# Every engine's step reordered with a quarter's distance, negatives found in VectorE's evictions, packed constants, projections made in gaps

## The diff under test

- The constants come as one packed transfer at the head of SyncE's queue instead of twelve small ones from ScalarE's; the first half of `xT` is read ahead of the fourth piece, and the GRUs' weights directly behind the second half.
- The projections are made in three parts: half of them between the third and fourth piece, eight blocks while VectorE builds the list, eight behind the list.
- GpSimd gathers `tab` and `adj` of two chunks (five before) ahead of the projections' store. `selfP` has a semaphore of its own and is waited for where the score is made.
- VectorE evicts quarters 0 and 2 by `min(x * 3e38, 1)`, and an added column of ones in the masked sums shows negative entries of these quarters; ScalarE evicts quarters 1 and 3 and passes over these alone.
- The sums under the masks trail the transposes by two quarters, `biased` by two chunks; attention starts a step later, with its units at other places in each engine's order.
- The denominators are summed into three columns beside the numerators; ScalarE copies both out, VectorE takes the reciprocal of three columns instead of 384, and TensorE spreads it back over the partitions by three fp32 matmuls (`spread`).

```diff
-            return q == QUARTERS - 1 or (q == 1 and c < CU)
+            return q % 2 == 1
...
+        arg_bank = lambda n: bank[ARG[n % 2]][:, 0:G3]
+        spread_bank = by_head(bank[TB[0]][:, 0:G3])
+        CU = last_of(0) + 3
+        A = {c: 2 * (c - CU) for c in range(CU, NC)}
+        B = {c: 2 * (c - CU) + 1 for c in range(CU, NC)}
...
+            nc.gpsimd.memset(P9[:, :, EC:ECN], 1.0).then_inc(s_set, 1)
...
+            sp.dma_start(cpack[:, :], d["cpack"]).then_inc(s_const, 16)
             own = d["ownr"].rearrange("(t p) j -> p t j", p=P)
-            for s in range(PIECES):
+
+            def piece(s):
                 sp.dma_start(prow[s], own[:, :, s * PJ:(s + 1) * PJ]).then_inc(piece_in[s], 16)
-            sp.dma_start(xT, d["xT"]).then_inc(s_xT, 16)
-            sp.dma_start(ownT[:, :], d["ownT"]).then_inc(s_hx, 16)
...
-                sp.wait_ge(s_p6e, 1)
-                sp.dma_start(p_dram.rearrange("(p t) k -> p (t k)", t=T), P6[:, :, :].rearrange("p t k -> p (t k)")).then_inc(s_pd, 16)
...
-                sp.wait_ge(tab_in[(NC - 1) % RB], 32 * ((NC - 1) // RB + 1))
...
+            def features(k):
+                sp.dma_start(xT[:, k * N // 2:(k + 1) * N // 2], d["xT"][:, k * N // 2:(k + 1) * N // 2]).then_inc(xT_in[k], 16)
+
+            piece(0)
+            piece(1)
+            piece(2)
+            features(0)
+            piece(3)
+            features(1)
+            sp.dma_start(opack[:, :], d["opack"]).then_inc(s_hx, 16)
+            sp.dma_start(lpack[:, :], d["lpack"]).then_inc(s_late, 16)
+
+            sp.wait_ge(s_p6e, 1)
+            sp.dma_start(p_dram.rearrange("(p t) k -> p (t k)", t=T), P6[:, :, :].rearrange("p t k -> p (t k)")).then_inc(s_pd, 16)
...
             def gather_self(c):
+                if c >= RB:
+                    pool.wait_ge(s_esp, c - RB + 1)
                 pool.indirect_dma_start(selfP[:, c, :], None, p_dram, bass.IndirectOffsetOnAxis(pidx[:, c:c + 1], axis=0),
-                                        bounds_check=last, oob_is_err=False).then_inc(tab_in[c % RB], 16)
+                                        bounds_check=last, oob_is_err=False).then_inc(self_in[c % RB], 16)
...
-            for c in range(RB):
+            for c in range(2):
                 gather_tab(c)
                 gather_rows(c)
             pool.wait_ge(s_pidx, 1)
             pool.wait_ge(s_pd, 16)
-            for c in range(RB):
-                gather_self(c)
-            for c in range(RB, NC):
+            gather_self(0)
+            gather_self(1)
+            for c in range(2, NC):
                 gather_tab(c)
                 gather_self(c)
                 gather_rows(c)
...
-                nc.vector.tensor_scalar(maskT[n % MR].rearrange("p b s -> p (b s)"), b16(n % 2), 0.0, None, ALU.is_gt).then_inc(s_evd, 1)
+                nc.vector.tensor_scalar(maskT[n % MR].rearrange("p b s -> p (b s)"), b16(n % 2), BIG, 1.0, ALU.mult, ALU.min).then_inc(s_evd, 1)
...
+                nc.vector.tensor_scalar(negcnt[:, c:c + 1], bank[EB][:, EC:ECN], 0.0, None, ALU.is_lt)
                 nc.vector.tensor_reduce(lin[:, c, :], bank[EB][:, 0:EC].rearrange("p (h v) -> p h v", v=PARTS), AX.X, ALU.add).then_inc(s_eread, 1)
+                dve.wait_ge(self_in[c % RB], 16 * (c // RB + 1))
+                dve.wait_ge(s_bias, c + 1)
                 dve.wait_ge(s_eread, c + 1)
-                dve.wait_ge(s_bias, c + 1)
-                return mark(nc.vector.tensor_tensor(full[:, c, :], lin[:, c, :], selfE[:, c, :], ALU.add))
+                return mark(nc.vector.scalar_tensor_tensor(full[:, c, :], selfP[:, c, 0:HEADS], dneg[:, c:c + 1], lin[:, c, :], ALU.mult, ALU.add))
...
-            def group_out(t):
-
-                dve.wait_ge(s_den, t + 1)
-                nc.vector.tensor_scalar(rden[:, :, :], by_head(den_bank(t)), 1e-30, None, ALU.max).then_inc(s_dread, 1)
+            def rates(t):
+
                 dve.wait_ge(s_dread, t + 1)
-                link(nc.vector.reciprocal(rden[:, :, :], rden[:, :, :]))
-                dve.wait_ge(s_num, UT * (t + 1))
-                nc.vector.tensor_tensor(NS[:, :, t * P:(t + 1) * P], by_head(bank[NSB][:, 0:G3]), rden[:, :, :], ALU.mult).then_inc(s_norm, 1)
+                link(nc.vector.tensor_scalar(den[:, t, :], den[:, t, :], 1e-30, None, ALU.max))
+                nc.vector.reciprocal(rden[:, t, :], den[:, t, :]).then_inc(s_rcp, 1)
+
+            def divided(t):
+
+                dve.wait_ge(s_raw, t + 1)
+                dve.wait_ge(s_spread, t + 1)
+                nc.vector.tensor_tensor(NS[:, :, t * P:(t + 1) * P], raw[t % 2][:, :, :], spread_bank, ALU.mult).then_inc(s_norm, 1)
...
-                if c:
-                    m = linear(c - 1)
                 if c - 1 in B:
                     weigh(B[c - 1])
                 if c:
+                    m = linear(c - 1)
                     m = leaky(c - 1, m)
                 if 0 < c < NC - 1:
...
-                if not on_act(c, 1):
-                    evict(c, 1)
-                if c:
...
-                    if c in A:
-                        weigh(A[c])
                     part(c - 1, 2, m)
                 evict(c, 2)
-                if c in A and ends(A[c]):
-                    group_out(unit(A[c])[0])
...
+                if c in A:
+                    weigh(A[c])
+                if c in group_at:
+                    rates(group_at[c])
+                if c - 1 in group_at:
+                    divided(group_at[c - 1])
...
-                nc.scalar.activation(dump[k], crow(c)[:, k * N // 2:(k + 1) * N // 2], ACT.Relu, scale=-1.0, accum_out=negrow[:, i:i + 1]).then_inc(s_nrow, 1)
+                nc.scalar.activation(dump[i % 2], crow(c)[:, q * QB * P:(q + 1) * QB * P], ACT.Relu, scale=-1.0, accum_out=negrow[:, i:i + 1]).then_inc(s_nrow, 1)
...
+            def group_out(t):
+
+                act.wait_ge(s_den, t + 1)
+                if t >= 2:
+                    act.wait_ge(s_norm, t - 1)
+                nc.scalar.activation(den[:, t, :], bank[NSB][:, G3:G3 + HEADS], ACT.Copy).then_inc(s_dread, 1)
+                nc.scalar.activation(raw[t % 2][:, :, :], by_head(bank[NSB][:, 0:G3]), ACT.Copy).then_inc(s_raw, 1)
+
             for c in range(NC):
+                evict(c, 1)
                 if c in A:
                     exps(A[c])
-                if on_act(c, 1):
-                    evict(c, 1)
-                check(c, 0)
+                check(c, 1)
+                if c in group_at:
+                    group_out(group_at[c])
+                evict(c, 3)
...
-                evict(c, 3)
...
-                check(c, 1)
+                check(c, 3)
...
-            pe.wait_ge(s_set, 7 + HEADS)
-            pe.wait_ge(s_diag, 1)
-            for s in range(PIECES):
...
-            pe.wait_ge(s_bconst, 6 + RT - 1)
+            def projections(first, last):
+
+                pe.wait_ge(s_ue, 1)
+                pe.wait_ge(xT_in[first // (T // 2)], 16)
+                for b in range(first, last):
+                    done = nc.tensor.matmul(bank[PB7][:, b * 2 * HEADS:(b + 1) * 2 * HEADS], xT[:, b * P:(b + 1) * P], U6[:, :], start=True, stop=True)
+                done.then_inc(s_p6, 1)
...
+            pe.wait_ge(s_diag, 1)
+            counts(0)
+            counts(1)
+            counts(2)
+            projections(0, T // 2)
+            counts(3)
...
+            projections(T // 2, T // 2 + 8)
...
-            pe.wait_ge(s_ue, 1)
-            pe.wait_ge(s_xT, 16)
-            for b in range(T):
-                last = nc.tensor.matmul(bank[PB7][:, b * 2 * HEADS:(b + 1) * 2 * HEADS], xT[:, b * P:(b + 1) * P], U6[:, :], start=True, stop=True)
-            last.then_inc(s_p6, 1)
-            pe.wait_ge(s_hx, 16 * NHX)
+            projections(T // 2 + 8, T)
...
-                    last = nc.tensor.matmul(bank[EB][:, 0:EC], maskT[(QUARTERS * c + q) % MR][:, b, :], P9[:, q * QB + b, :], start=(q == 0 and b == 0), stop=(q == QUARTERS - 1 and b == QB - 1))
+                    last = nc.tensor.matmul(bank[EB][:, 0:ECN], maskT[(QUARTERS * c + q) % MR][:, b, :], P9[:, q * QB + b, :], start=(q == 0 and b == 0), stop=(q == QUARTERS - 1 and b == QB - 1))
...
                     pe.wait_ge(s_mrow, t + 1)
-                    if n:
-                        pe.wait_ge(s_p, n)
-                elif u == 1:
-                    if t:
-                        pe.wait_ge(s_dread, t)
-                else:
+                if n >= 2:
                     pe.wait_ge(s_p, n - 1)
...
                 if u == 0 and t:
+                    pe.wait_ge(s_raw, t)
+                nc.tensor.matmul(bank[NSB][:, 0:G3], tabx(c), wgt[n % 2][:, :, :].rearrange("p h i -> p (h i)"), start=(u == 0), stop=(u == UT - 1)).then_inc(s_num, 1)
+                if u == UT - 1:
+                    pe.wait_ge(s_acc, accs(n))
+                    for h in range(HEADS):
```

(133 more changed lines are left out.)

169 lines of the change are left out of this document (73 added, 96 removed).

## The computation

```python
A = adj - diag(adj)
edge_output = gru(A @ x, x)                            # first set of weights
for W, a in heads:                                     # three heads
    hW = x @ W
    hp, hm = (A > 0) @ hW, (A < 0) @ hW
    e_plus  = leaky_relu(concat([hp, hm]) @ a)
    e_minus = leaky_relu(concat([hm, hp]) @ a)
    att = softmax(where(A > 0, e_plus, where(A < 0, e_minus, -9e15)), axis=1)
    edge_support += (att * A) @ hW
node_output = gru(edge_support / 3, x)                 # second set
out = layernorm(x + diag(adj)[:, None] * (edge_output + node_output))
```

## The kernel as it stood

| what | value |
|---|---|
| time, median of 3 runs | 308.76 us (308.13 to 310.17) |
| time of the profiled execution | 306.55 us |
| span of the profiled execution, slowest core | 304.7 us |
| PE (TensorE matmul) busy | 179.2 us (59%) |
| DVE (VectorE) busy | 124.5 us (41%) |
| ACT (ScalarE) busy | 122.0 us (40%) |
| POOL (GpSimd) busy | 55.4 us (18%) |
| list of nodes complete (last block of the list summed) | 44.9 us |
| first mask written by VectorE in the main loop | 89.1 us |
| last piece of the main loop's last chunk, about | 260 us |

### One profiled run, no edit

How to read it: one execution, slowest core, us unless ns; L and a number is a source line. 1 busy time by engine, 2 the same in 40 slices (tenths; PEclk the granted TensorE clock), 3 DMA queues, 4 the chain that set the end, 5 groups by cost and what they waited for, 6 DMA issues and landing times.

```text
span 304.7 us, 4034 instructions; the slowest of 8 cores (297.2 to 304.7 us)
## 1 busy us (share of the span) xinstructions
PE 179.2 (59%) x1537; PEld 126.6 (42%) x1537; DVE 124.5 (41%) x382; ACT 122.0 (40%) x158; POOL 55.4 (18%) x68
## 2 busy tenths in 40 slices
PE   0002649940027696678676776858576678988430
PEld 0002549820026464567554553435444345444420
DVE  0005170010045425553535345482635744595771
ACT  0002980050007746575944434346543436152240
POOL 9200107502333412333223121000000000000000
PEclk9999999999999999999655865596855869999795
DMA  7989924999602657326766174200000000000000
GB/s 197 313 281 311 351 87 145 303 308 327 243 21 54 231 230 285 114 73 263 287 234 226 67 286 132 110 2 0 3 0 1 2 0 0 0 2 1 0 17 25
DMA packets 9713, 42.14 MB, mean 138 GB/s; under 512 B 2699, under 2 KB 5271, under 8 KB 7929
## 3 DMA queue, kind: packets, MB, share of 16 engines
q0 software_dynamic: 3456, 28.90, 26.9%
q1 hardware_dynamic: 4624, 12.36, 12.6%
q10 hardware_dynamic: 1608, 0.57, 0.8%
HBM read 46.63 MB, written 0.36 MB: 154 GB/s over the span
## 4 chain that ended last, share of the span: by engine, by line
PE 41%; DVE 24%; DMA 19%; issue 6%; another core or an unknown queue 5%; ACT 1%; SPq 0%; DVEq 0%; POOLq 0%
PE psum L1048 13%; DMA arena<-in_ownr 11%; PE psum L1131 7%; DMA selfP<-p_rows,pidx 4%; DMA p_rows<-P 4%; DVE rden L705 3%; DVE arena L637 3%; PE psum L1122 2%; PE psum L1057 2%; DVE wgt L691 2%; DVE cmax L670 2%; PE psum L1073 2%; PE psum L1112 2%; PE psum L1091 2%
## 5 line engine op out<-in xcount | busy, mean ns | idle before, releaser
L637 DVE TENSOR_SCALAR arena<-psum 128x1024 bf16<-128x1024 bf16 x38 | 26.2, 691 | 77.0 <-PE psum L1048 77.0
L1048 PE MATMUL psum<-identb,arena 128*128 128x128 bf16 x480 | 56.7, 293 | 0.8 <-DVE P L611 0.8
L891 ACT ACTIVATE arena<-arena 128x2048 bf16<-128x2048 f32 x30 | 57.0, 1902 | 0.0
L900 ACT ACTIVATE arena<-psum 128x1024 bf16<-128x1024 bf16 x22 | 22.5, 1023 | 67.8 <-PE psum L1048 67.7
L1048 PEld LDWEIGHTS psum<-identb,arena 128*128 128x128 bf16 x480 | 43.9, 132 | 8.1 <-issue 3.9
L1057 PE MATMUL psum<-P,arena 128*128 128x9 bf16 x480 | 23.1, 172 | 31.7 <-DVE arena L637 25.1
L1131 PE MATMUL psum<-wgt,arena 128*128 128x384 f32 x48 | 28.8, 690 | 20.4 <-DVE wgt L691 17.4
L1057 PEld LDWEIGHTS psum<-P,arena 128*128 128x128 bf16 x480 | 21.1, 108 | 43.7 <-DVE arena L637 25.3
L507 POOL DMA_INDIRECT arena<-in_adj,gidx x15 | 15.0, 998 | 66.1 <-ACT arena L891 52.7
L917 ACT ACTIVATE arena<-psum 128x384 f32<-128x384 f32 x24 | 11.6, 489 | 38.0 <-PE psum L1112 37.7
L1009 PE MATMUL psum<-onesb,arena 128*128 128x1 bf16 x128 | 3.8, 165 | 30.0 <-DVE arena L558 28.5
(11 more groups left out here) (158 smaller groups left out, 256.9 us busy)
## 6 DMA issues: line engine op xcount, KB each, us to landing
arena<-in_ownr SPq DMA_DIRECT2D x4, 2048.0 KB, 22.3
arena<-in_xT SPq DMA_DIRECT2D x1, 2048.0 KB, 33.2
Wh<-in_Wh SPq DMA_DIRECT2D x2, 192.0 KB, 23.2
Wi<-in_Wi SPq DMA_DIRECT2D x2, 192.0 KB
ownT<-in_ownT SPq DMA_DIRECT2D x1, 256.0 KB, 23.9
ownx<-in_ownx SPq DMA_DIRECT2D x1, 256.0 KB
out<-arena SPq DMA_DIRECT2D x2, 128.0 KB, 1.8
arena<-in_tab,gidx POOLq DMA_INDIRECT x15, 6.9
```

The lines of the kernel that those rows point to most:

```text
L637: nc.vector.tensor_scalar(maskT[n % MR].rearrange("p b s -> p (b s)"), b16(n % 2), 0.0, None, ALU.is_gt).then_inc(s_evd, 1)
L891: nc.scalar.activation(dump[k], crow(c)[:, k * N // 2:(k + 1) * N // 2], ACT.Relu, scale=-1.0, accum_out=negrow[:, i:i + 1]).then_inc(s_nr ...
L900: nc.scalar.activation(maskT[n % MR].rearrange("p b s -> p (b s)"), b16(n % 2), ACT.Sign).then_inc(s_eva, 1)
L1048: last = nc.tensor.transpose(b16(n % 2)[:, b * P:(b + 1) * P], high(crow(c)[:, k * P:(k + 1) * P]), identb[:, :])
```

## On the chip

The edit saved 19.1% of the run time.

The changed kernel takes 249.94 us (median of 4 runs, 249.55 to 250.28) against 309.01 us: 0.8095 of the time before, with a 95% interval of 0.805 to 0.814.

What follows compares the result with a forecast made beforehand. The prediction took the way into the main loop, a chain with nearly every engine idle, and TensorE's waits in the loop's steps as the bounds. It summed 308.8 - 22 - 16 - 3 to about 268 us, range 254 to 287 us.

Steps and rivals of the forecast that it cites:

- the two places: The two stretches said to carry the change: the way into the main loop, and the loop's steps.
- the loop's term: Main loop: producer-consumer distance and less ScalarE work save about 1.2 us on each of some 13 steps, 16 us.
- The way to the other side: Main loop: denser matmuls sink the clock to 0.50, 13 steps cost 31 us, about 315 us; slower had chance 0.02.
- The lighter work: Main loop: less for ScalarE to do, counted with the quarter's distance in the 16 us, no size of its own.
- The way in: Up to the first score: projections moved earlier, shorter queues, masks not waiting; first score at about 71 us, 22 us earlier.
- 3 us for the reciprocals: Three reciprocals of 2.57 us go, some 4 us of them on the path, less the spreading's cost; 3 us taken off.

## Review

### Why the prediction was right in direction and wrong in size

The forecast was 268 us in a range from 254 to 287 us; measured were 249.94 us. The direction and the two places were right; the loop's term was a third of what came.

**The main cause** is the new order of the engines' work in the main loop. With the old order put back in TensorE, VectorE and ScalarE, and everything else left changed, the kernel took 308.03 us, where the changed kernel takes 249.94 us and the one before 309.01 us.

**The step that failed** is "about 1.2 us less on each of some 13 steps, 16 us in all". The loop, from VectorE's first score to its last, became 51.5 us shorter (161.3 to 109.8 us on the slowest core). The prediction saw TensorE wait 3.3 us of a 12.6 us step and counted a third of that as removable; it counted nothing off the busy 9.3 us, and the clock only as a danger. Both were wrong. In the last seven steps, those with attention in them, TensorE's idle time fell from 26.7 to 4.1 us, since what it had waited for, VectorE's weights (14.6 us) and split scores (10.0 us), are now asked for a quarter or more later. And its busy time there fell from 68.1 to 50.4 us, as the granted clock rose from a mean of 0.66 of full speed to 0.88. So of 40.3 us gained in these steps, 22.6 are idle time and 17.7 busy time. Most of the 17.7 go with the clock (busy time times clock is 44.9 and 44.4 us); an estimated 3 us are four matmuls of the weighted sums that now come behind the loop. The first seven steps gained the other 11.2 us, 6.3 of them idle time; how much the clock gave there is open, since its record and the matmuls' durations disagree in that stretch.

Why a place in the order weighs so much: TensorE takes its program in order, and while a weighted sum waits for its weights, the next quarter's transposes stand behind it, and with them the mask, the sums and the next score. The Trainium skill, "PSUM — Partial Sum Buffer", section "Engine vs sequencer instructions", says that matmuls start and complete in program order. The trace agrees: with the weighted sums and the scores' transpose alone moved forward again, the kernel took 276.46 us, and in its last seven steps, 74.9 us long, TensorE waited 10.8 us for weights, though the transposes behind didn't need them. With the sums under the masks alone moved back to one quarter behind their transposes it took 260.39 us.

**The way to the other side** was that denser matmuls let the clock sink to 0.50, for 315 us. The opposite happened. In the last seven steps of the kernel before, TensorE waited up to 1.5 us at a time for the split scores and up to 3.1 us for the weights, and the clock was 0.66; after, it stood idle 4.1 us in all seven and had 0.88 (on core 1, 2.1 us in 50.6 us, and 0.93). Ten spare matmuls a step put into one of the idle places of the kernel before made it 9 us faster (0.9729 of before, 0.9692 to 0.9765), and the matmuls that it had already took less time. So idle time costs by the clock too; that the clock's whole rise comes from the idle time removed is argued from these runs, not shown by one of its own. The Trainium skill, "TensorE: Matmul & The Clock Gate", section "HAM oscillation — how this bites in real kernels", tells of a kernel whose groups of matmuls are parted by waits for DMA: the clock falls in each wait, and the next group starts slowly. The trace agrees in the direction, with waits for VectorE of at most 3.1 us: 0.66 with them and 0.88 without.

**The lighter work** of ScalarE was counted together with the order. It is worth little: with its passes over whole rows put back, the kernel took about 254.4 us, 4 us more by the median and not clear of noise (245.02 to 257.33 us); with the lighter work kept and the order undone, the loop took 165.7 us, no less than before the change.

**The way in**, the stretch up to the first score, was right as a mechanism and too large for the core that counts. The first score was forecast at 71 us, 22 us earlier. Core 1 makes it at 71.6 us; the slowest core at 79.8 us, 14.1 us earlier, after 12.7 us in two waits whose releaser the profile doesn't name. The projections' store, which was to find fewer transfers ahead of it, is nearly as slow as it was: 11.08 us on core 1, 11.60 us before. With the old way in put back alone the kernel took 261.05 us, 11.1 us more.

**The tail**, the stretch behind the last score, had no term of its own. The prediction took off 3 us for the reciprocals, and they are cheap now, 0.18 us each where they took 2.57 us; what that alone brought was not tried. But the tail became 9.0 us longer: TensorE is busy 38.3 us there for 29.0 us, with 146 matmuls seen for 110 and a clock of 0.79 for 0.88. Attention starts a step later and leaves more of itself behind the loop (24 matmuls of weighted sums for 20). In every run with the later start the tail of the profiled execution took 52.4 to 58.5 us, in the two without it 49.5 and 51.0 us.

### What to carry to other kernels

An engine that takes its program in order should find the results it needs already made: put each consumer as far behind its producer in that program as the producer's chain is long, and fill the place between with work that is ready. When forecasting, count such a wait for its own time and then ask what the clock will do without it: in the last seven steps here the idle time gave 22.6 us and the busy time another 17.7. Don't take the busy time of a stretch with a granted clock of 0.66 as a floor, and check the clock's record against the duration of one matmul that repeats. Lightening an engine that is busy for half a step was worth nothing here as long as the order made others wait for its latency.

### What the runs showed of the hardware that was not expected

- Useless matmuls can pay: ten a step, about 140 in all, made the kernel before 2.7% faster, and its granted clock in the late loop went from 0.66 to 0.69.
- The mean granted clock of a stretch doesn't always tell at what speed the matmuls ran. In the first part of the loop, 531 matmuls were busy 46.0 us at a recorded 0.97 (the changed kernel with the sums moved back) and 526 matmuls 46.3 us at 0.61 (with the two consumers moved forward). In the late part the record and the durations agree: before and after the change, busy time times clock is 44.9 and 44.4 us.
- Dense work need not bring the clock down. From 150 to 165 us of the changed kernel all four cores 0 to 3 had 1.00 with TensorE busy 90 to 100% of the time.
- While the first chunks are gathered, one half of the chip can fall behind. In the changed kernel the first score came at 69.6 to 71.7 us on cores 0 to 3 and at 75.9 to 80.1 us on cores 4 to 7, and on the slowest core ScalarE and VectorE stood up to 10.5 and 6.5 us without a releaser that the profile names, while the DMA moved 269 GB/s (70 to 80 us). With ScalarE's passes over whole rows it was cores 0 to 3 that came late (76.4 to 81.1 us against 69.0 to 71.9), and so it was with the old order in the loop; with the old way in, both halves came between 87.3 and 93.8 us. What holds them was not tried. It is a part of what decides the metric: core 1 of the changed kernel ended 24.3 us earlier than the slowest, of which 8.2 us stand at the first score, 10.6 us come in the loop and 5.5 us in the tail.
